# Turning the relu'd blocks of a graph layer by DMA transposes in place of fp32 transposes on TensorE

**Trace summary.** How to read it: one execution, slowest core, us unless ns; L and a number is a source line. 1 busy time by engine, 2 the same in 40 slices (tenths; PEclk the granted TensorE clock), 3 DMA queues, 4 the chain that set the end, 5 groups by cost and what they waited for, 6 DMA issues and landing times.

```text
span 1844.3 us, 47506 instructions
## 1 busy us (share of the span) xinstructions
PE 1565.1 (85%) x13011; PEld 1197.5 (65%) x13012; DVE 925.6 (50%) x3133; ACT 809.4 (44%) x2168; POOL 193.7 (11%) x736
## 2 busy tenths in 40 slices
PE   0677888888878787787776799999999999999997
PEld 0422455555555555565544688888888888888886
DVE  3555778777767776776656322222222222222333
ACT  0466778777777777777654311111111111111000
POOL 1421111111111111111004200000000000000000
PEclk9998999999999999999877899999999999999999
DMA  2000000000000000000001200000000000002002
GB/s 91 1 1 1 1 2 1 1 1 1 1 1 1 1 1 2 2 1 2 1 7 54 107 23 20 20 21 20 20 20 23 20 20 20 20 20 92 27 23 75
DMA packets 29945, 35.26 MB, mean 19 GB/s; under 512 B 2648, under 2 KB 28741, under 8 KB 29672
## 3 DMA queue, kind: packets, MB, share of 16 engines
q1 hardware_dynamic: 29800, 33.88, 5.7%
HBM read 24.12 MB, written 9.75 MB: 18 GB/s over the span
## 4 chain that ended last, share of the span: by engine, by line
PE 72%; issue 10%; DVE 8%; DVEq 3%; ACT 2%; DMA 1%; ACTq 1%; SPq 1%; POOLq 0%; POOL 0%
PE ps L963 38%; PE ps L898 9%; PE ps L390 5%; PE ps L872 5%; PE ps L875 5%; PE ps L878 5%; PE ps L888 4%; DVEq L237 3%; PE ps L379 2%; DVE lo_rows L684 1%; DVE h L698 1%; DVE key_rows L686 1%; DMA wgt_raw<-in_edge_weight 1%; ACT lo_rows L452 1%; DVE lo_rows L690 1%
## 5 line engine op out<-in xcount | busy, mean ns | idle before, releaser
L963 PE MATMUL ps<-z,adj 128*128 128x256 f16 x6250 | 731.1, 273 | 3.5 <-DVE z L788 2.2
L963 PEld LDWEIGHTS ps<-z,adj 128*128 (+1 forms) x6250 | 609.6, 98 | 90.0 <-issue 4.9
L452 ACT ACTIVATE lo_rows<-lo_rows,scal 128x128 f16<-128x128 f16 x666 | 239.0, 399 | 73.7 <-DVE lo_rows L684 73.4
L684 DVE TENSOR_SCALAR lo_rows<-iota_lo,scal 128x128 f16<-128x128 f16 x666 | 165.4, 248 | 201.5 <-issue 148.9
L872 PE MATMUL ps<-key_rows,lo_rows 128*128 128x400 f16 x666 | 236.4, 355 | 26.5 <-DVE key_rows L686 25.4
L898 PE MATMUL ps<-y,wadjT 128*128 (+1 forms) x1875 | 240.4, 275 | 4.4 <-ACT wadjT L476 2.3
L875 PE MATMUL ps<-key_rows,lo_rows 128*128 128x400 f16 x666 | 237.0, 356 | 2.6 <-ACT lo_rows L452 2.0
L878 PE MATMUL ps<-key_rows,lo_rows 128*128 128x400 f16 x666 | 236.2, 355 | 1.2 <-DVE lo_rows L690 0.2
L353 POOL TENSOR_TENSOR scal<-tab,win_key 128x4 f32 (+1 forms) x666 | 139.3, 210 | 738.4 <-ACT lo_rows L452 348.1
L898 PEld LDWEIGHTS ps<-y,wadjT 128*128 128x128 f16 x1875 | 180.8, 99 | 53.1 <-ACT wadjT L476 9.5
L686 DVE TENSOR_SCALAR key_rows<-iota_key,scal 128x400 f16<-128x400 f16 x666 | 210.8, 317 | 0.0
(11 more groups left out here) (114 smaller groups left out, 1110.2 us busy)
## 6 DMA issues: line engine op xcount, KB each, us to landing
base_ring<-base_scratch SPq DMA_DIRECT2D x125, 128.0 KB, 2.0
x_scratch<-h SPq DMA_DIRECT2D x5, 640.0 KB, 2.9
base_scratch<-base_ring SPq DMA_DIRECT2D x25, 128.0 KB, 1.7
h<-x_scratch SPq DMA_DIRECT2D x1, 3200.0 KB, 11.2
h<-in_x SPq DMA_DIRECT2D x1, 3072.0 KB
result<-h SPq DMA_DIRECT2D x4, 640.0 KB
result<-h SPq DMA_DIRECT2D x1, 512.0 KB
w<-in_L_gnn_W SPq DMA_DIRECT2D x1, 256.0 KB, 10.4
```

The costliest lines, as they stand in the source:

```text
L452: nc.scalar.activation(rows[:, q, 1, :], rows[:, q, 0, :], ACT.Copy, scale=scal[:, s, q, 2:3]).then_inc(wh_made[s][q], 1)
L684: nc.vector.tensor_scalar(rows[:, q, 0, :], iota_lo[:], scal[:, s, q, 1:2], None, ALU.is_equal).then_inc(lo_made[s][q], 1)
L963: last = nc.tensor.matmul(ps[:, AGG + j, 0:width], adj[:, it * G + j, b, :], z[:, (1 - parity) * NB + b, half * D:half * D + width], start ...
```

**Old kernel.**

| | us |
|---|---|
| median of 3 runs (lowest to highest) | 1852.04 (1849.03 to 1852.49) |
| profiled execution, its span | 1844.3 |
| TensorE matmuls busy in the span | 1565.1 (85%) |
| VectorE busy | 925.6 (50%) |
| ScalarE busy | 809.4 (44%) |
| matmuls of line 963 (the layers' sums), 6250 of them | 731.1 |

**Reference program.**

```python
# 3125 nodes x 256 features, 50000 edges; segment_sum adds messages at their target nodes
x = layernorm(x + (segment_sum(edge_weight * x[src], dst) @ W0.T + b))
def gcn_layer(x0, x):                        # on the x just made
    agg = segment_sum(x[src], dst) / max(deg, 1)
    return (0.1 * x0 + 0.9 * agg) @ W1
out = relu(gcn_layer(x, x))
for _ in range(4):
    out = relu(gcn_layer(x, out))
return layernorm(x + out)
```

**Modification.** ScalarE's relu writes the high fp16 half of the block (`osplit`), VectorE makes the low half, and ScalarE then issues one DMA transpose of both halves (128 x 512 fp16) from SBUF to SBUF into `outT`, which has three slots in place of two. TensorE no longer transposes in the layers, and the splitting of the turned block falls away. The product stands at b = 21, where it stood at b = 18. The first block of the layers (of `h`) goes the same way.

```diff
@@ PE, in layer_block
-                    if b == 10 and item_too:
-                        pe.wait_ge(relu_done, count(relu_done, g + 1))
-                        turn_item(item, j, outb, TB_LAYERS)
-                    if b == 18 and item_too:
-                        multiply_item(item, j, w1s)
+                    if b == 21 and item_too:
+                        multiply_turned(item, layer * (NB // G) + it, j)
@@ PE
+        def multiply_turned(item, it, j):
+            s = SLOT[j]
+            nc.tensor.wait_ge(z_lo, count(z_lo, slot_free(item, j)))
+            nc.tensor.wait_ge(outT_ready[s], count(outT_ready[s], (turns_before(it, j) + 1) * 16))
+            n = 0
+            for k in range(KC):
+                for a, b in ((0, 0), (0, 1), (1, 0)):
+                    last = nc.tensor.matmul(ps[:, ZB + j % 2, 0:D], outT[:, s, a, k, :], w1s[:, k, b, :],
+                                            start=(n == 0), stop=(n == 3 * KC - 1))
+                    n += 1
+            last.then_inc(product, 1)
@@ ACT
+            def turn_split(item, it, j):
+                s = SLOT[j]
+                act.wait_ge(product, count(product, item - 1))
+                act.wait_ge(lo_split, count(lo_split, item + 1))
+                act.nop().then_inc(turn_next, 1)
+                nc.scalar.dma_start_transpose(outT[:, s].rearrange("p a k c -> p (a k) c"),
+                                              osplit[:, s].rearrange("p a d -> p (a d)")).then_inc(outT_ready[s], 16)
...
             def item_before(layer, parity, it, j):
-                split_item_hi(item, j, TB_LAYERS)
...
+                    after, j_after = layer * (NB // G) + it + (j + 1) // G, (j + 1) % G
+                    s = SLOT[j_after]
+                    act.wait_ge(outT_ready[s], count(outT_ready[s], turns_before(after, j_after) * 16))
                     act.wait_ge(agg_read, count(agg_read, g + 1))
-                    nc.scalar.activation(outb[:], pre[:], ACT.Relu).then_inc(relu_done, 1)
+                    nc.scalar.activation(osplit[:, s, 0, :], pre[:], ACT.Relu).then_inc(relu_done, 1)
+                    turn_split(2 * NB + g + 1, after, j_after)
@@ DVE
-                split_item_lo(item, j, TB_LAYERS)
...
                             scaled(layer, it, j).then_inc(agg_read, 1)
+                            dve.wait_ge(relu_done, count(relu_done, g + 2))
+                            s = SLOT[(j + 1) % G]
+                            nc.vector.scalar_tensor_tensor(out=osplit[:, s, 1, :], in0=pre[:], scalar=0.0,
+                                                           in1=osplit[:, s, 0, :], op0=ALU.max,
+                                                           op1=ALU.subtract).then_inc(lo_split, 1)
```

More of the change, by code:

```diff
@@ L143, in gnn_resnorm_kernel @@
     shared = at[0]
-    outT, outT_end = place("outT", (P, 2, 2, KC, P), F16, shared)
+    outT, outT_end = place("outT", (P, 3, 2, KC, P), F16, shared)
     o = shared
@@ L155, in gnn_resnorm_kernel @@
     w1s, o = place("w1s", (P, KC, 2, D), F16, outT_end)
-    outb, o = place("outb", (P, D), F32, o)
+    osplit, o = place("osplit", (P, 3, 2, D), F16, o)
     pre, o = place("pre", (P, D), F32, o)
@@ L174, in gnn_resnorm_kernel @@
     AGG, ZB = 0, 6
-    TB, TB_LAYERS = (5, 4), (5, 5)
+    TB = (5, 4)
+    SLOT, TURN, TURNS = (0, 1, 2, 0, 1), (0, 0, 0, 1, 1), (2, 2, 1)
     NPAIR = (NB + 1) // 2
@@ L210, in gnn_resnorm_kernel @@
     base_loaded = [sem(f"base_loaded{j}") for j in range(G)]
+    outT_ready, turn_next = [sem(f"outT_ready{s}") for s in range(3)], sem("turn_next")
     x1_stored, x1_loaded, out_stored, ones_made = sem("x1_stored"), sem("x1_loaded"), sem("out_stored"), sem("ones_made")
@@ L217, in gnn_resnorm_kernel @@
     step_sems = scal_ready, lo_made, key_made, wh_made, wl_made, rows_used
+    BIAS.update({s: 16 for s in outT_ready})
     BIAS.update({s: 1 for kind in step_sems for side in kind for s in side})
@@ L371, in _, with turns_before @@
                                             ALU.subtract, ALU.mult).then_inc(x1_ready, 1)
+        def turns_before(it, j):
+            return it * TURNS[SLOT[j]] + TURN[j]
         def turn_item(item, j, source, tb=TB):
-            nc.tensor.wait_ge(lo_split, count(lo_split, slot_free(item, j) if tb is TB else item))
+            nc.tensor.wait_ge(lo_split, count(lo_split, slot_free(item, j)))
             for k in range(KC):
@@ L429, in _ @@
         def _(act):
-            start(act, hi_split, z_hi, cnt_copied, wgt_hi, wadjT_copied, relu_done, base_written)
+            start(act, *outT_ready, hi_split, z_hi, cnt_copied, wgt_hi, wadjT_copied, relu_done, base_written)
             for s in range(3):
@@ L552, in layer_blocks @@
                     item_before(layer, parity, it, j)
+                    after, j_after = layer * (NB // G) + it + (j + 1) // G, (j + 1) % G
+                    s = SLOT[j_after]
+                    act.wait_ge(outT_ready[s], count(outT_ready[s], turns_before(after, j_after) * 16))
                     act.wait_ge(agg_read, count(agg_read, g + 1))
-                    nc.scalar.activation(outb[:], pre[:], ACT.Relu).then_inc(relu_done, 1)
+                    nc.scalar.activation(osplit[:, s, 0, :], pre[:], ACT.Relu).then_inc(relu_done, 1)
+                    turn_split(2 * NB + g + 1, after, j_after)
             act.wait_ge(x1_ready, count(x1_ready, NB))
-            nc.scalar.activation(outb[:], h[:, NB - 1, :], ACT.Copy).then_inc(relu_done, 1)
+            nc.scalar.activation(osplit[:, 0, 0, :], h[:, NB - 1, :], ACT.Copy).then_inc(relu_done, 1)
             act.wait_ge(x1_stored, 16 * (NB // G))
+            turn_split(2 * NB, 0, 0)
             with act.Fori(0, LAYERS // 2) as pair:
@@ L787, in _ @@
             dve.wait_ge(relu_done, count(relu_done, 1))
+            nc.vector.tensor_tensor(out=osplit[:, 0, 1, :], in0=h[:, NB - 1, :], in1=osplit[:, 0, 0, :],
+                                    op=ALU.subtract).then_inc(lo_split, 1)
+            dve.wait_ge(lo_split, count(lo_split, 2 * NB + 1))
             nc.vector.memset(z[:, NB:2 * NB, 2 * D:ZW], 1.0).then_inc(ones_made, 1)
@@ L794, in _ @@
                             item_before(layer, 1 - odd, it, j)
-                            dve.wait_ge(relu_done, count(relu_done, layer * NB + it * G + j + 1))
+                            g = layer * NB + it * G + j
+                            dve.wait_ge(relu_done, count(relu_done, g + 1))
                             scaled(layer, it, j).then_inc(agg_read, 1)
+                            dve.wait_ge(relu_done, count(relu_done, g + 2))
[3 more added lines that the diff above has]
+                                                           op1=ALU.subtract).then_inc(lo_split, 1)
             item_before(LAYERS - 1, 1, 0, 0)
```

**Predicted.** The prediction took TensorE as the bound: 1852 - 22 = 1830 us without the transposes, plus 50 us of waits for the DMA transpose and about 3 us at layers' starts, gives 1883 us, range 1827 to 2040 us.

**Effect.** Slower: a run takes 0.59% more time than it did.

The changed kernel takes 1862.48 us (median of 4 runs, 1860.32 to 1865.39), the kernel before in the same runs 1852.26 us (1849.03 to 1856.58). The ratio is 1.0059, with a 95% interval from 1.0041 to 1.0077: about 10 us slower. The profiled execution has a span of 1863.6 us.

The account below looks back on a forecast made before the run.

Parts of the forecast that it names:

- TensorE is the bound, and its transposes cost 0.22 us a block, 22 us in all.: In a block TensorE's matmuls follow without a gap; removing two transposes saves 0.22 us, over 101 blocks 22 us.
- The transpose takes about 3.0 us, and TensorE stands 0.5 us a block, 50 us.: The DMA transpose, guessed at about 3.0 us, makes TensorE wait 0.5 us in each of 100 blocks, 50 us.
- the 2.5 us from issue to product: Time for the transpose to land, from its issue near 1305.8 to the product at 1308.3: about 2.5 us.
- The room counts from the sum's end (the degree step), which the change does not move.: Degree step at 1303.91 as before, relu at 1305.23, low half ending near 1305.75, then the transpose issued near 1305.8.
- A few us at layers' starts for the later product.: At the layers' starts the later product meets b = 24, adding a few us, about 3 in the sum.
- Every transpose lands alike.: Not stated in the prediction, which used one landing time of about 3.0 us and one wait of 0.5 us for 100 blocks.

**Why the prediction missed the size.**

The prediction said slower, 1883 us, 31 us above the kernel before; measured were 10 us. That it came out slower at all was luck: the transposes were not too slow, and the time went to two waits that the prediction did not name.

- **TensorE is the bound, and its transposes cost 0.22 us a block, 22 us in all.** Right for the price in a block. With the new waits taken away (the reload of x1 held back until the last transpose had landed, and the product kept behind the relu's halves), a block took 6.23 us in place of 6.44 us, and the whole kernel was 0.46% faster than the one before. That is 8.5 us and not 22: between the first product and the last, the ordinary blocks of that run gained 13.2 us, but the groups' starts took 6.40 us each, hardly less than before, and the layers' starts still lost 1.9 us. What holds the groups' starts there was not tried.
- **The transpose takes about 3.0 us, and TensorE stands 0.5 us a block, 50 us.** This is the step that failed. It was a guess upward from a plain load's 2.0 us, and the transposes landed in 2.4 us, inside the 2.5 us from issue to product that the prediction had worked out. On transposes of TRN2 the Trainium skill says, in Advanced Engine Details and Errata, section X-Bar Transpose (TRN2), that they are "as fast as regular DMAs". This trace agrees but for 0.4 us: 2.4 us beside 2.0 us for a plain load of the same size, which comes from outside SBUF. With 2.4 us put in, the prediction's own sum would have been about 1833 us, faster, where the kernel became slower: the guess also stood in for losses that the sum did not contain.
- **The room counts from the sum's end (the degree step), which the change does not move.** Wrong, and this is where most of the gain went. VectorE works in program order, and it keeps the product's low half ahead of the degree step. In the kernel before, 14 matmuls of the block stood behind the product, the low half was kept by 2.0 us after the product's start, and the degree step waited for the sum's end and came at 2.5 us. With the product at b = 21 only 8 matmuls stand behind it; the low half is still kept only by 2.0 us after the product's start, and the degree step, at 1.95 us by the profile, follows directly on it and no longer on the sum's end. So product, both halves kept, degree step, relu, low half, transpose, next product is a closed ring of 6.3 us, 0.1 us above TensorE's own work of 6.2 us. It gave back nearly half of the transposes' gain in ordinary blocks: they fell by 7.2 us in all, and by 13.3 us once the product was kept behind the low half. At groups' starts, where in two of the four layers the low half is kept 0.6 us later than elsewhere and the base is added another 0.2 us later, the ring is 7.2 us there: 7.3 us lost over 16 groups. Moving the keeping behind the low half brought the kernel from 0.59% slower to even with the one before. Putting the product 4 matmuls later changed neither the block nor the time. Putting it back at b = 18 lengthened the other ring, through the sum, to 6.9 us, and the kernel took 1911 us in one run.
- **A few us at layers' starts for the later product.** Right in kind: seven intervals there lost 4.7 us. The move of the product by itself, with TensorE still transposing, made the kernel 0.45% slower (0.24% to 0.66%): 4.5 us at layers' starts, 3.2 us at groups' starts, 0.6 us at the end.
- **Every transpose lands alike.** Not said, but assumed, and wrong for one of 101: the last one was issued 2 us after the 3.2 MB reload of x1 and landed after 10.2 us. TensorE stood for 7.1 us. Holding the reload back until that transpose had landed took 9 us off.

So the main cause of the 10 us is two waits that swallow a real gain: the ring through the keeping of the product (11 us by the run that opened it) and one transpose behind a large load (9 us). Without both, the kernel is 8.5 us faster than before. The run that opened the ring also made the addresses of a layer's first block constants, and a sixth of what its blocks gained (2.7 of 16.7 us) stands at the layers' starts. It also points to why the keeping is late at a group's start: the address of that block is worked out in registers there, with more steps in the two layers that show 7.2 us, and in the second layer's first block the keeping of the low half started 1.3 us behind the product's start with a constant address and 2.3 us with one from registers. For the other groups' starts this was not tried. The same lateness stands in the kernel before, where TensorE did not wait for it.

**What to carry to other kernels.**

When a step moves later in a loop, follow what every engine does in program order behind it: a step that nobody waited for, here the keeping of the product, can come to stand ahead of the step that starts the next round, and the ring then closes through it. Before giving a short, waited-for transfer to the DMA engines, look for the large transfers that run at the same moment; a single meeting cost here 9 us, where 101 turnings on TensorE had cost 22. A price guessed too high can hide that the sum lacks terms, so write down, for the side where the price is low, which rings remain.

**What the runs showed of the hardware.**

- A DMA transpose of 128 x 512 fp16 from SBUF to SBUF lands in 2.4 us, and its issue holds ScalarE's queue for 1.21 us; the issue of a plain load of the same 128 KB holds SyncE's queue for 0.33 us, and the load lands in 2.0 us. The 101 transposes moved 13.25 MB in 54944 packets, about 240 bytes each:

```profile
q10 hardware_dynamic: 54944, 13.25, 3.6%
```

- A transpose issued 2 us behind a 3.2 MB load on another queue landed in 10.2 us, 1.8 us after the load itself (issued at 1700.42 us, landed after 10.4 us): another queue gave it no precedence.
- After the 7.1 us in which TensorE stood, six matmuls took 1.44 us where they take 0.81 us at full clock, which is near the 1.2 GHz level; the granted clock of the stretch from 1700 to 1760 us is 0.91, and 1.00 in the kernel before and in the run with the reload held back. The columns of the windows view are the stretch, its length, busy times by engine, granted clock, DMA share and GB/s; of the changed kernel, then of the one with the reload held back:

```profile
1700.00:1760.00 60.00, 52.43 (x448) 44.53 (x446) 16.65 (x59) 1.01 (x3) 0.00 (x0) 0.91 0.25 86
```

```profile
1700.00:1760.00 60.00, 59.40 (x532) 51.83 (x533) 20.10 (x71) 1.01 (x3) 0.00 (x0) 1.00 0.26 91
```

From the last product to the end the changed kernel took 150.9 us, and 148.9 us with the reload held back (149.1 us in the kernel before). By this difference the lower clock had a part of about 2 us in the 9, an estimate from single executions.

- In the first block of the second layer VectorE started to keep the low half 2.3 us behind the product's start with addresses worked out in registers, and 1.3 us behind it with constant addresses on ScalarE and VectorE.
